# Transposes of the identity ahead of the first weights, and another order of the first loads, in a gated cross-attention and feed-forward block

### What is the reference?

```python
# attention, hidden_q = layernorm(x), kv_c = context
q_hk = (hidden_q @ Wq.T).reshape(b, s, H, K)                 # 512 -> 16 x 128
q_big = einsum('bshk,hkq->bshq', q_hk, w_kc_q)               # 128 -> 384
kv_rope = kv_c * cos[None] + _rotate_half(kv_c) * sin[None]
q_r = einsum('bshq,hqr->bhsr', q_big, W_qr)                  # 384 -> 64
k_r = einsum('bld,hdr->bhlr', kv_rope, W_kr)                 # 128 -> 64
attn = softmax(einsum('bhsr,bhlr->bhsl', q_r, k_r))
ctx_c = einsum('bhsl,bld->bhsd', attn, kv_rope)
out = einsum('bhsd,hkd->bshk', ctx_c, w_kc_kv).reshape(b, s, H * K) @ Wo.T
x = x + tanh(g_xattn[0]) * out
# feed-forward on layernorm(x)
gate = silu(bit_linear(y, gate_w, gate_b)); val = bit_linear(y, val_w, val_b)
x = x + tanh(g_ffn[0]) * bit_linear(gate * val, out_w, out_b)
```

### Which lines change?

TensorE transposes the identity twelve times before its first real transposes; the results go to a part of PSUM bank 0 that nothing reads before it is overwritten (columns 384 to 511). SyncE no longer issues the context and the sine table; it begins with the first slice of w_kc_q, then the first slice of w_kc_kv (formerly ScalarE's), then that of W_qr. ScalarE issues context, sine, cosine and the first slice of W_kr, in this order.

```diff
@@ -48,6 +48,7 @@
 MAXIMA = 2 * NJ + 4
+WARM = 12
 FIRST = (0, 1, 2, 3, 4, 6, 8)
@@ -247,14 +248,14 @@
         @block.sync
         def _(sp):
-            sp.dma_start(kv_sb, ctx_v).then_inc(l_kv, 16)
-            sp.dma_start(sin_sb, sin_t[0:P]).then_inc(l_kv, 16)
             for i in range(NL):
                 h = slice(2 * FIRST[i], 2 * FIRST[i + 1])
                 if i:
                     sp.dma_start(wckv_sb[:, h, :], Wckv[h].rearrange("h k d -> k h d")).then_inc(l_wckv[i], 16)
                     sp.dma_start(wkr_sb[:, h, :], Wkr[h].rearrange("h d r -> d h r")).then_inc(l_wkr[i], 16)
                 sp.dma_start(wcq_sb[:, h, :], Wcq[h].rearrange("h k q -> k h q")).then_inc(l_wcq[i], 16)
+                if i == 0:
+                    sp.dma_start(wckv_sb[:, h, :], Wckv[h].rearrange("h k d -> k h d")).then_inc(l_wckv[i], 16)
                 sp.dma_start(wqr_sb[:, h], Wqr[h].rearrange("h (p c) r -> p h c r", c=3)).then_inc(l_wqr[i], 16)
@@ -468,9 +469,10 @@
         @block.scalar
         def _(act):
+            act.dma_start(kv_sb, ctx_v).then_inc(l_kv, 16)
+            act.dma_start(sin_sb, sin_t[0:P]).then_inc(l_kv, 16)
             act.dma_start(cos_sb, cos_t[0:P]).then_inc(l_cos, 16)
             h = slice(0, 2 * FIRST[1])
-            act.dma_start(wckv_sb[:, h, :], Wckv[h].rearrange("h k d -> k h d")).then_inc(l_wckv[0], 16)
             act.dma_start(wkr_sb[:, h, :], Wkr[h].rearrange("h d r -> d h r")).then_inc(l_wkr[0], 16)
@@ -731,6 +733,8 @@
+            for _ in range(WARM):
+                pe.transpose(B01[:, 0, CQ:CQ + P], ident[:, :], ident[:, :])
             turn_cq(0)
             pe.wait_ge(s_rope, 4)
```

### What did one profiled run look like?

The page is one execution under the profiler, slowest core; times in us unless marked ns, Lnnn a source line. Parts: engine busy times, 40 slices in busy tenths (PEclk is TensorE's granted clock), DMA queues, the critical chain, the costliest instruction groups (busy, mean ns, idle before and its releaser), DMA issues.

```text
span 501.9 us, 7324 instructions
## 1 busy us (share of the span) xinstructions
PE 474.2 (94%) x2424; PEld 237.7 (47%) x2424; DVE 403.8 (80%) x734; ACT 248.5 (49%) x384; POOL 191.4 (38%) x207
## 2 busy tenths in 40 slices
PE   4997999999799999999999969899999999999995
PEld 3775884433455555555555524344444444444442
DVE  1378777656867999999999986799999989988782
ACT  2664997654554555444424221446544555455440
POOL 0000000000424777777778754233454443333510
PEclk9999999999999999999999988999999999999999
DMA  8996000056533889899978433033443433334433
GB/s 250 338 394 255 0 1 1 0 190 229 167 127 126 203 218 236 219 220 215 244 144 145 107 79 75 4 65 67 89 95 78 103 81 77 86 86 88 91 76 110
DMA packets 100511, 67.53 MB, mean 135 GB/s; under 512 B 76288, under 2 KB 82944, under 8 KB 99968
## 3 DMA queue, kind: packets, MB, share of 16 engines
q1 hardware_dynamic: 99792, 66.87, 50.9%
q10 hardware_dynamic: 688, 0.26, 0.2%
HBM read 45.61 MB, written 4.19 MB: 99 GB/s over the span
## 4 chain that ended last, share of the span: by engine, by line
PE 75%; DVE 13%; POOL 4%; issue 3%; ACT 2%; DMA 2%; SPq 1%; DVEq 0%; POOLq 0%; ACTq 0%
PE B L919 22%; PE B L825 11%; PE B L850 10%; PE B L941 9%; PE B L801 5%; PE B L772 5%; POOL RA L391 2%; DVE RA L1101 2%; PE B L911 2%; PE B L839 2%; PE B L757 1%; PE B L701 1%; PE B L720 1%; PE B L713 1%; DVE RA L1091 1%
## 5 line engine op out<-in xcount | busy, mean ns | idle before, releaser
L919 PE MATMUL B<-GA,RA 128*128 128x512 bf16 x512 | 116.2, 380 | 0.5 <-DMA RA<-RA 0.5
L850 PE MATMUL B<-VA,RA 128*128 128x512 f16 x384 | 88.1, 387 | 4.5 <-DVE RA L1091 4.5
L825 PE MATMUL B<-GA,RA 128*128 128x512 f16 x384 | 86.1, 379 | 2.7 <-DVE RA L1085 1.7
L391 POOL TENSOR_SCALAR RA<-RA,gam 128x1024 bf16<-128x1024 f32 x24 | 69.3, 2886 | 27.5 <-DVE RA L1101 18.8
L919 PEld LDWEIGHTS B<-GA,RA 128*128 128x128 bf16 x512 | 47.4, 98 | 60.6 <-issue 7.3
L565 ACT ACTIVATE RA<-B 128x512 f16<-128x512 f32 x32 | 17.4, 594 | 96.6 <-PE B L839 96.6
L941 PE MATMUL B<-VA 128*128 128x512 bf16 x256 | 60.0, 379 | 2.2 <-DMA VA<-VA 2.2
L850 PEld LDWEIGHTS B<-VA,RA 128*128 128x128 f16 x384 | 38.2, 100 | 48.8 <-issue 8.5
L825 PEld LDWEIGHTS B<-GA,RA 128*128 128x128 f16 x384 | 37.3, 98 | 49.1 <-issue 3.4
L650 ACT ACTIVATE GA<-B,unscale 128x512 f32<-128x512 f32 x64 | 43.2, 686 | 31.4 <-PE B L919 30.8
L1255 DVE SCALAR_TENSOR_TENSOR VA<-B,unscale,GA 128x512 f32<-128x512 f32 x64 | 47.0, 747 | 14.1 <-PE B L919 10.7
(11 more groups left out here) (126 smaller groups left out, 679.6 us busy)
## 6 DMA issues: line engine op xcount, KB each, us to landing
RA<-L_ffn_gate_w SPq DMA_DIRECT2D x16, 512.0 KB, 4.2
RA<-L_ffn_out_w SPq DMA_DIRECT2D x16, 512.0 KB, 4.0
RA<-L_ffn_val_w SPq DMA_DIRECT2D x16, 512.0 KB, 4.1
VA<-L_xattn_Wq SPq DMA_DIRECT2D x4, 1024.0 KB, 11.8
XA<-L_xattn_Wo SPq DMA_DIRECT2D x4, 1024.0 KB, 13.7
XA<-x SPq DMA_DIRECT2D x4, 1024.0 KB, 9.0
out<-XA SPq DMA_DIRECT2D x16, 256.0 KB, 2.2
VA<-L_xattn_w_kc_q SPq DMA_DIRECT2D x4, 384.0 KB, 5.6
```

What stands on the lines that cost most here:

```text
L391: pool.tensor_scalar(below, unit_p[:, i, :], gam[:, 3, m:m + 1], None, ALU.is_lt).then_inc(u_below, 1)
L825: mm = pe.matmul(B01[:, half, :], xnT[:, s, xp, m, :], GA[:, gp, m, b, 512 * half:512 * half + 512], start=(n == 0), stop=(n == 3 * DM - 1))
L850: mm = pe.matmul(B45[s][:, :], probT[:, s, pp, j, :], VA[:, b, vp, j, :], start=(j == 0 and n == 0), stop=(j == NJ - 1 and n == 2))
L919: mm = pe.matmul(bank, xqT[:, s, m, :], w[:, c // 2, m, 512 * (c % 2):512 * (c % 2) + 512], start=(first and m == 0), stop=(not first and ...
```

### How long did it take before?

| | |
|---|---|
| time, median of 3 runs | 503.76 us (501.93 to 504.8) |
| the profiled execution's own time | 503.75 us |
| its span in the trace | 501.9 us |
| mean granted clock of TensorE | 0.993 |
| TensorE busy | 474.2 us, 94% |
| VectorE busy | 403.8 us, 80% |
| ScalarE busy | 248.5 us, 49% |
| GpSimd busy | 191.4 us, 38% |
| chain that ended last, by engine | PE 75%, DVE 13%, POOL 4%, issue 3%, ACT 2%, DMA 2% |
| first 5 us: TensorE busy, DMA share, GB/s | 0.00 us, 0.45, 124 |
| 5 to 10 us | 3.30 us, 1.04, 336 |
| 10 to 15 us | 4.31 us, 1.14, 319 |
| 15 to 20 us | 5.00 us, 1.12, 325 |
| granted clock in each of these four stretches | 1.00 |
| SyncE's first load issued (context) | 0.73 us |

### Faster or slower?

Run time stayed within half a per cent, down by 0.25%.

The changed kernel takes 502.58 us (median of 20 executions, 499.97 to 503.35), the kernel before 503.77 us (median of 20, 501.67 to 504.80). The ratio is 0.9975, with a 95% interval of 0.9963 to 0.9987: 1.2 us faster, within half a per cent. That lies inside the predicted range (498.9 to 503.0), with a gain of two fifths of the 3.1 us forecast.

What follows compares the result with a forecast made beforehand. TensorE was taken as the bound: first waiting for weights, then on almost the whole chain. Earlier weights (1.0 us) plus a faster pace (2.1 us) gave 3.1 us, so 503.76 - 3.1 = 500.7 us, range 498.9 to 503.0.

Steps and rivals of the forecast that it cites:

- the 3.1 us forecast: Whole kernel: gain of 1.0 us from earlier weights plus 2.1 us from the faster TensorE pace, giving 500.7 us.
- The weights are issued 1.0 us sooner, and that is worth 1.0 us: Kernel start: the weights' transposes can start at about 5.5 us, as TensorE waits for the first weights; 1.0 us.
- the one that kept the tables' old landing times: Kernel start: context and sine keep their issue times, cosine moves back about 1 us, rope ends near 6 instead of 5.52.
- The pace rises some 4 us sooner, worth 2.1 us: TensorE's slow start: identity transposes absorb the slow pace, so later groups run faster; 2.4 us, counted as 2.1.
- The groups that the prediction wanted 45% shorter: TensorE groups L690 (1.24 us), next L685 and L690 (about 1.5), L701 (1.28), L713 (1.33): about 45% shorter, 2.4 us.
- the one counted with 1.33 us: The L713 group, where the slow stretch ends: 1.33 us, among the groups to run about 45% shorter.
- TensorE is busy from 2.3 us on: Kernel start: twelve slow transposes take 3.0 us and end near 5.3, before the weights land, keeping TensorE busy.
- It carries to the end: Rest of the kernel: TensorE stays on the chain, later weights lie a few us ahead, so 3.1 us should last.
- The strongest way to the other side: Kernel start: context, tables and weights compete for DMA engines, rope ends late, TensorE waits and slows again; 504.5 us.

### Why was the prediction wrong in its size?

**The main cause.** The change gained 1.2 us (503.77 to 502.58) and not the 3.1 us forecast, because TensorE was not kept busy between its early start and the dense work, and its clock was not at its higher level there. In the traced execution of the changed kernel the clock, once risen, fell back: TensorE stood 1.5 us for the rope arithmetic from 6.3 us on and 0.3 us for VectorE, the granted clock fell at 9.1 us and read 0.50 from 10 to 15 us, and it came back at 15.9 us. With fourteen further transposes of the identity, in this wait for the rope and in a later one of 0.7 us for ScalarE, and no other change, the clock read 1.00 throughout this stretch and the kernel took 500.28 us, 2.3 us less. With only ten in the wait for the rope it took 500.38 us, and with only four in the wait for ScalarE 500.28 us (both on another chip, where the kernel before took 503.36).

**The weights are issued 1.0 us sooner, and that is worth 1.0 us: wrong.** The first real transposes did start sooner, by 1.45 us with the change and by 1.9 us with the load order alone. But they were not what TensorE waited for in the end. The sine table, issued at 1.25 us as before, took 4.8 us to land instead of 2.9; the cosine, issued at 1.78 us, took 5.0 instead of 2.3. The rope arithmetic ended at 7.70 us, where the prediction said near 6, and the transposes of the roped context began at 7.75 us against 8.13: 0.4 us won. The load order alone measured 0.5 us (503.37 against 503.85, ratio 0.9991, interval 0.9977 to 1.0005), and the two load orders with the clock held up differ by 0.4 us. The step that failed is the one that kept the tables' old landing times while 384 KB of weights were put in front of them in time. In the four other traces with this load order the sine took 4.2 to 4.4 us and the cosine 4.5 to 4.8. The Trainium skill, page "DMA: Bandwidth & Descriptors", section "Queues, rings and completion order", says that each DMA engine takes turns, packet by packet, between the queues that have work for it; the later landings in this trace agree with that, though no run here moved the tables alone.

**The pace rises some 4 us sooner, worth 2.1 us: wrong in assuming that TensorE stays busy and the pace stays up.** The first six real transposes took 1.11 us instead of 1.52, so in the traced execution the clock rose while they ran. Then it fell for 6.8 us. The groups that the prediction wanted 45% shorter were not: the first group on the roped context took 0.92 us instead of 1.24, but the three behind it took what they had taken before (0.69 and 0.85, then 1.28 us), the one counted with 1.33 us took 1.48, and the next one, at the fast pace in the kernel before, 1.72 instead of 1.06. In this execution the term of 2.1 us was a loss of about 0.5 us (0.3 won, 0.8 lost), which ate the 0.4 us of the earlier start. The prediction's "TensorE is busy from 2.3 us on" left out the wait that the late rope put behind the first transposes; the waits for the copies of VectorE and ScalarE were there before. The size of the term was sound for a clock that stays up: with the waits filled the same groups took 0.71, 0.44 and 0.43, 0.68 and 0.81 us, together 2.3 us less than in the kernel before, and the stage behind the head pairs started 3.1 us sooner (46.46 against 49.56 us).

**It carries to the end: right.** With the waits filled the lead at 46.46 us was 3.1 us, the span was 3.6 us shorter and the median 3.6 us lower (500.28 against 503.85). Nothing behind the head pairs takes it back.

**The strongest way to the other side: the right mechanism at the wrong price.** The prediction named a late rope after which TensorE falls back to its slow pace, and gave it 504.5 us. In the traced execution this is what happened, and even there it cost the gain and little more: TensorE ran slow up to 15.9 us, about 1 us longer than in the kernel before, the stage behind the head pairs started 0.1 us later, and the execution took 503.32 us. The median, 502.58 us, kept 1.2 us of gain.

**What the median hides.** The changed kernel's executions go from 499.97 to 503.35 us, and only one has a trace. The three fastest have spans of 498.2 to 498.3 us, the same as the profiled execution with both waits filled (498.3), and a mean clock of 0.997; it is likely that the clock stayed up in them. Nine have the mean clock of the traced one, 0.989 or 0.990, while the 45 executions of the kernel before that were measured with the experiments have 0.993 to 0.997; it is likely that it fell in them too. For the other eight, 502.50 to 503.04 us with 0.993 to 0.995, it is open whether the clock fell or had not yet risen, as in the trace with the twelve transposes and the old load order, where the first six real transposes took 1.55 us at 6.71 us. So the added transposes may hold the clock in some executions and bring it up in others, and the runs do not separate the two.

The mean clock alone does not tell, as it also holds a fall near 300 us (0.82 from 295 to 300 us and 0.50 from 300 to 305 in the kernel before): executions of the kernel before at 501.28 and at 504.65 us both have 0.997.

The Trainium skill, page "TensorE: Matmul & The Clock Gate", section "What's actually happening", says that the number of slow matmuls at the start of one and the same kernel varies from run to run; no run here counts them over several executions, but the spreads are in line with it: 3.1 us for the kernel before, 3.4 us for the changed kernel, 4.3 us with the transposes and the old load order, 0.5 us with both waits filled. The same page, section "A second HAM failure mode: psum-queue depth-cycling", tells of another kernel whose clock goes down and up because of short idle times between groups of matmuls; this trace agrees in so far as the clock went down once behind waits of 1.5 and 0.3 us.

**What stays open.** Why filling either wait is enough isn't settled: it gave 500.4 and 500.3 us, yet in the changed kernel's trace the clock fell at 9.1 us, before the second wait began at 9.61. Whether the tables would land in time if they were issued ahead of the weights, with the twelve transposes in place and no fillers, is answered only in part: with the old load order and the twelve transposes the kernel took 503.20 us, with a wait for the weights in place of that for the rope.

### What carries over to other kernels?

Transposes that raise TensorE's clock ahead of the first weights are worth their sum only if TensorE stays busy behind them, so list every wait up to where the work becomes dense, and try to fill those too: here four useless transposes that take 0.6 us went with a median 2.3 us lower. When a large load is moved ahead of small ones on another queue, give the small ones new landing times before you count the gain, and ask which of the two operands TensorE will then wait for. When the executions of one kernel spread over several microseconds, as here, look at each of them and not at the median alone, and remember that one trace shows one of them.

### What did the hardware show that was not expected?

- The granted clock of the kernel before reads 1.00 in all stretches from 0 to 20 us, while six transposes took 1.52 and 1.28 us there and 0.68 us later. The slow pace at the start is seen only in the durations; the fall at 9 us in the changed kernel, after the clock had once risen, is also seen in the column (0.53, then 0.50).
- A clock that had risen fell although no wait of TensorE was longer than 1.5 us (the waits ahead of the fall at 9.1 us were 1.5 and 0.3 us).
- With transposes running from 2.31 us in both, the pace rose before 6.3 us in the changed kernel's trace, and not before 8.0 us in that of the old load order with eighteen transposes (six real ones still took 1.55 us from 6.52 us on).
- A table of 64 KB issued at the same time, 1.25 us, landed after 2.9 us ahead of 384 KB of weights on the same queue, and after 4.8 us behind them on another.
